# Third layer norm: more matmuls of ones ahead of, between and behind the turned halves

## The chip, the cores and the metric

The kernel runs on all 8 cores of one Trainium2 chip. Every core executes the same program on its own 128 rows of the input, and no core waits for another. A run's time is that of the core that ends last, in device microseconds; lower is better. Engines are named as in the profile: PE (TensorE, the matmuls), PEld (its weight loads), DVE (VectorE), ACT (ScalarE), POOL (GpSimd) and SP, which issues most of the transfers. In the profile one fp32 matmul of this program leaves two records, so seven matmuls of ones in the code are "x14" in a row. Words on a number of ones here mean records unless they say otherwise.

## The reference

Three blocks follow one another, each with a residual and with a layer norm ahead of it: cross attention with a context, a cosine attention with a gelu MLP, and a layer of 32 experts, of which each token uses the one with the largest router logit.

```python
x = x + _L0_xattn_ref(_layernorm(x), ctx_768, Wq, bq, Wk, bk, Wv, bv, Wo, bo)
x = x + _L0_attn_ref(_layernorm(x), W_Q, W_K, W_V, W_O, ln1_w, ln1_b, ln2_w, ln2_b, W1, b1, W2, b2)
x = x + _L0_ffn_ref(_layernorm(x), router_w, router_b, weights1, bias1, weights2, bias2)

# _L0_ffn_ref, on x_flat of 1024 x 512
logits = x_flat @ router_w.T + router_b
routed_idx = jnp.argmax(logits, axis=-1)
def expert_mlp(w1, b1, w2, b2):
    h = jax.nn.relu(x_flat @ w1 + b1)
    return jax.nn.relu(h @ w2 + b2)
y_all = jax.vmap(expert_mlp)(weights1, bias1, weights2, bias2)
out_flat = y_all[routed_idx, jnp.arange(n)]
```

## The kernel before

A core holds its 128 tokens on the 128 partitions. Each engine has its own instruction list, written out by hand, and semaphores tie the lists together. Nothing is reordered by a scheduler, so the order of a list is the order of the code.

Most products are made from a rounded high part and a low remainder of each operand (`mm3`, lines 794 to 796). The high parts are casts on ACT (line 432 for the expert weights) and the low parts are subtractions on POOL (line 222) or DVE (line 472).

At each boundary between stages stands a layer norm. The third one lies between the MLP's last product (`mlp_down(3)`, two halves of 256 columns) and the router. DVE adds the product to the residual (lines 702 and 706), takes the sums of each half (475), merges them (479), adds the epsilon (488) and subtracts the mean from each half of `xn` (712). PE then turns `xn` in four pieces of 128 columns (`turn_tokens`, line 804), two for each half: the left half after the first subtraction, the right half after the second. ACT copies the left half out of PSUM (444) and rounds it (446); DVE does the same for the right half (714, 716). Then come the router's four matmuls (1050) and the experts' first products (1065).

While DVE works on the norm, PE has nothing to compute. The code fills a part of that time with matmuls of a tile of ones on itself, whose result nobody reads (`keep_warm`, line 815). They stand in PE's list like any other matmul: what follows them starts after them. At the third norm there are `KEEP_WARM - 4` = 7 of them, 14 records, all ahead of the turning. The first two norms of the main path have 11 matmuls each, 22 records, in the same place.

Of the kernel before, what the change touches and what calls it, by code (L numbers as in the profile page):

```python
# [26 lines left out]
WARM_UP, KEEP_WARM = 9, 11  # L27
# [13 lines left out]
def build(nc, x, ctxT, Wq, Wk, Wv, Wo, WQK, WV, WO, W1, W2, E1, E2, e2, columns, rows, consts, out):  # L41
    from contextlib import ExitStack
    with ExitStack() as ctx:
# [77 lines left out]
        bank = [ps[:, 512 * i:512 * (i + 1)] for i in range(8)]  # L121
# [667 lines left out]
        def _(pe):  # L789
# [8 lines left out]
            def pair(f):  # L798
                return [f(0), f(1)]

            def turn_tokens(sem, n, left, right):
                for k in range(KD):
                    pe.wait_ge(S["ln_out"], 2 * n + k // 2 + 1)
                    ins = turn((left, right)[k // 2][:, k * P:(k + 1) * P], xn[:, k * P:(k + 1) * P], ident)
                    if k % 2 == 1:
                        ins.then_inc(S[sem], 1)
# [4 lines left out]
            def keep_warm(n, b):  # L811


                for _ in range(n):
                    mm(bank[b][:, 0:P], ones[:], ones[:], start=True, stop=True)  # L815
# [104 lines left out]
            def turn_input():  # L920
                pe.wait_ge(S["cst_in"], 16)
                turn_tokens("xT_mm", 0, bank[4], bank[4])
# [25 lines left out]

            keep_warm(KEEP_WARM, 2)
            turn_tokens("t_mm", 1, bank[1], bank[3])  # L950
            pe.wait_ge(S["wqk_in"], 16)
            for kind in range(2):
# [59 lines left out]

            keep_warm(KEEP_WARM, 1)
            turn_tokens("t_mm", 3, bank[5], bank[6])

            def mlp_up(gq):
# [25 lines left out]
                    mlp_up(gq + 1)  # L1042
                mlp_down(gq)

            keep_warm(KEEP_WARM - 4, 0)
            turn_tokens("t_mm", 4, bank[0], bank[6])
            pe.wait_ge(S["fT_act"], 5)
            pe.wait_ge(S["fT_dve"], 5)
            for k in range(KD):
# [125 lines left out]
```

## Time and profile before

| what | value |
|---|---|
| median of 3 runs | 189.71 us |
| the runs | 188.93, 195.31 and 189.71 us |
| time of the profiled execution | 188.19 us |
| its span on the slowest core (core 3) | 186.2 us |
| spans of the 8 cores | 177.1 to 186.2 us |
| busy share of PE on the page | 91% |

The span runs from a core's first instruction to its last; 2.0 us of the profiled execution's time lie outside it. The clock in the profile is the one granted to TensorE: 1.00 stands for 2.4 GHz and 0.50 for 1.2 GHz. Times in rows are microseconds from the start of that core's span.

### The profile page before, as it was taken

What the parts mean: (1) busy time and instruction counts of PE and PEld (TensorE: products, weight loads), DVE (VectorE), ACT (ScalarE), POOL (GpSimd) and SP (SyncE); (2) the same over time, 40 slices, a digit from 0 to 9 for tenths busy, and PEclk for the clock granted to TensorE, in tenths of its full rate; (3) what the DMA queues carried; (4) which work ended last, traced back from release to release, by engine and by line L of the source; (5) the groups of instructions that cost most, each with busy time, mean ns of one, the idle gap of its engine ahead of it and who ended that gap; (6) DMA issues with size and microseconds to landing.
All of it is one profiled execution on the core that took longest, in us unless ns stands there. A gap on an engine that the chain in (4) does not pass through costs nothing.

```text
span 186.1 us, 3160 instructions; the slowest of 8 cores (177.1 to 186.2 us)
## 1 busy us (share of the span) xinstructions
PE 169.9 (91%) x1256; PEld 138.3 (74%) x1256; DVE 112.7 (61%) x222; ACT 92.0 (49%) x146; POOL 114.8 (62%) x86
## 2 busy tenths in 40 slices
PE   7399999989998998897997999977899999999993
PEld 7278956867675888775987988965777788877772
DVE  0380774524557454899983324747929679779941
ACT  2420726243476348891277576975065677740000
POOL 0010892199225899004808999999597797999200
PEclk9999999999999999999999999999789999999999
DMA  4999999400515009319784399999998994000001
GB/s 128 256 310 294 299 325 348 178 0 4 185 48 190 35 7 324 127 21 370 289 308 166 104 340 342 310 340 326 340 391 299 373 282 169 0 0 4 0 0 56
DMA packets 7118, 36.68 MB, mean 197 GB/s; under 512 B 800, under 2 KB 1312, under 8 KB 3264
## 3 DMA queue, kind: packets, MB, share of 16 engines
q1 hardware_dynamic: 6672, 35.70, 56.0%
q10 hardware_dynamic: 432, 0.79, 1.4%
q8 instruction: 10, 0.16, 0.4%
q14 instruction: 4, 0.03, 0.1%
HBM read 36.22 MB, written 0.26 MB: 196 GB/s over the span
## 4 chain that ended last, share of the span: by engine, by line
PE 45%; DVE 22%; POOL 13%; DMA 9%; ACT 5%; issue 4%; DVEq 0%; POOLq 0%
PE psum L1065 13%; POOL split_arena L222 9%; DVE split_arena L472 8%; PE psum L794 6%; PE psum L796 5%; PE psum L795 5%; DMA plain_arena<-E 5%; DMA plain_arena<-ctxT 3%; DVE split_arena L760 2%; PE psum L861 2%; PE psum L873 2%; PE psum L822 2%; PE psum L827 2%; PE psum L828 2%; POOL split_arena L219 2%
## 5 line engine op out<-in xcount | busy, mean ns | idle before, releaser
L222 POOL TENSOR_TENSOR split_arena<-plain_arena,split_arena 128x512 fp32r<-128x512 f32 (+1 forms) x49 | 89.5, 1859 | 18.3 <-DVE plain_arena L637 11.5
L472 DVE TENSOR_TENSOR split_arena<-plain_arena,split_arena 128x512 fp32r<-128x512 f32 (+2 forms) x31 | 43.1, 1414 | 25.1 <-ACT split_arena L440 11.0
L794 PE MATMUL psum<-split_arena 128*128 128x512 f32 (+1 forms) x120 | 45.7, 381 | 2.7 <-DVE split_arena L472 1.2
L795 PE MATMUL psum<-split_arena 128*128 128x512 f32 (+1 forms) x120 | 43.4, 362 | 0.0
L796 PE MATMUL psum<-split_arena 128*128 128x512 f32 (+1 forms) x120 | 43.4, 362 | 0.0
L432 ACT CAST split_arena<-plain_arena 128x2048 fp32r<-128x2048 f32 x16 | 30.6, 1910 | 12.1 <-PE psum L1065 5.3
L794 PEld LDWEIGHTS psum<-split_arena 128*128 128x128 f32 x120 | 22.6, 188 | 11.5 <-issue 3.2
L796 PEld LDWEIGHTS psum<-split_arena 128*128 128x128 f32 x120 | 22.6, 189 | 3.7
L795 PEld LDWEIGHTS psum<-split_arena 128*128 128x128 f32 x120 | 22.7, 189 | 2.9
L1065 PE MATMUL psum<-split_arena 128*128 128x512 f32 x96 | 24.8, 414 | 0.0
L1065 PEld LDWEIGHTS psum<-split_arena 128*128 128x128 f32 x96 | 18.7, 198 | 4.7 <-issue 0.8
L232 POOL TENSOR_SCALAR plain_arena<-plain_arena,exp_recips 128x512 f32<-128x512 f32 x16 | 10.8, 694 | 16.7 <-DVE exp_recips L522 16.7
L1022 PEld LDWEIGHTS psum<-plain_arena 128*128 128x128 f32 x128 | 14.7, 192 | 0.7 <-issue 0.5
L1022 PE MATMUL psum<-plain_arena 128*128 128x128 f32 x128 | 14.8, 275 | 0.3 <-ACT plain_arena L386 0.3
L331 ACT ACTIVATE plain_arena<-psum,minus_max 128x512 f32<-128x512 f32 x16 | 10.8, 688 | 8.7 <-DVE minus_max L527 8.7
L760 DVE SCALAR_TENSOR_TENSOR split_arena<-psum,constant_columns,split_arena 128x256 fp32r<-128x256 f32 x32 | 13.0, 477 | 0.1
L226 POOL TENSOR_TENSOR rstd<-rstd,minus_half 128x1 f32<-128x1 f32 x5 | 2.8, 563 | 16.0 <-DVE rstd L488 16.0
L815 PE MATMUL psum<-ones 128*128 128x128 f32 x76 | 11.2, 311 | 1.0 <-POOL ones L250 1.0
L219 POOL TENSOR_SCALAR split_arena<-plain_arena 128x512 fp32r<-128x512 f32 (+2 forms) x7 | 7.8, 1114 | 6.5 <-DMA plain_arena<-ctxT 5.9
L815 PEld LDWEIGHTS psum<-ones 128*128 128x128 f32 x76 | 10.6, 225 | 1.0 <-POOL ones L250 1.0
L527 DVE TENSOR_REDUCE minus_max<-psum 128x1 f32<-128x512 f32 x16 | 10.1, 682 | 1.8 <-PE psum L861 1.8
L873 PE MATMUL psum<-constant_columns,plain_arena 128*128 128x128 f32 x64 | 8.6, 277 | 0.6 <-POOL plain_arena L232 0.6
(118 smaller groups left out, 192.4 us busy)
## 6 DMA issues: line engine op xcount, KB each, us to landing
plain_arena<-E SPq DMA_DIRECT2D x16, 1024.0 KB, 9.1
plain_arena<-W SPq DMA_DIRECT2D x8, 1024.0 KB, 5.9
plain_arena<-WO SPq DMA_DIRECT2D x2, 1024.0 KB, 11.3
plain_arena<-WV SPq DMA_DIRECT2D x2, 1024.0 KB, 10.0
plain_arena<-ctxT SPq DMA_DIRECT2D x6, 256.0 KB, 9.9
plain_arena<-Wq SPq DMA_DIRECT2D x1, 1024.0 KB, 11.1
plain_arena<-Wo SPq DMA_DIRECT2D x1, 1024.0 KB, 15.2
plain_arena<-Wk ACTq DMA_DIRECT2D x3, 256.0 KB, 7.3
```

Of the source, the lines that this page charges most:

```text
L219: return g.tensor_scalar(dst, src, 1.0, 1.0, ALU.mult, ALU.mult)
L222: return g.tensor_tensor(dst, src, hi.bitcast(F32), ALU.subtract)
L432: a.copy(ex[j][:, 0], ex_raw[j]).then_inc(S["ex_hi"], 1)
L472: return d.tensor_tensor(dst, src, hi.bitcast(F32), ALU.subtract)
L760: ins = d.scalar_tensor_tensor(out=hid[i % 4][:, :, e], in0=idx.unsqueeze(1).to_broadcast([P, 2, P]), scalar=enum[:, 4 * i + e:4 * i + e + 1],
L794: mm(dst, w[1], m[0], start=first, stop=False)
L795: mm(dst, w[0], m[1], start=False, stop=False)
L796: return mm(dst, w[0], m[0], start=False, stop=last)
L815: mm(bank[b][:, 0:P], ones[:], ones[:], start=True, stop=True)
L873: ins = turn(RING[n % 4][:, r * P:(r + 1) * P], probs[:, 4 * g + r, kc * P:(kc + 1) * P], ident)
L1022: ins = mm(UP[gq][:, c * P:(c + 1) * P], w1_raw[gq][:, k, c * P:(c + 1) * P], fT[:, k], start=i == 0, stop=i == KD - 1)
L1065: ins = mm(UP[i % 4], xT[:, sx, k], ex[j][:, se, k], start=se == 1 and k == 0, stop=sx == 1 and k == KD - 1)
```

## The change

`turn_tokens` gets a parameter for ones between its two halves, which is 0 in all its other calls. At the third norm the ones ahead of the turning become 11 matmuls (22 records), three matmuls (six records) come between the left and the right half, and two (four records) behind the right half, ahead of PE's wait for the copies that the router needs. The new ones between and behind write bank 7, which the router writes next. Nothing else moves.

```diff
-            def turn_tokens(sem, n, left, right):
+            def turn_tokens(sem, n, left, right, between=0):
                 for k in range(KD):
+                    if k == 2:
+                        keep_warm(between, 7)
                     pe.wait_ge(S["ln_out"], 2 * n + k // 2 + 1)
                     ins = turn((left, right)[k // 2][:, k * P:(k + 1) * P], xn[:, k * P:(k + 1) * P], ident)
...
-            keep_warm(KEEP_WARM - 4, 0)
-            turn_tokens("t_mm", 4, bank[0], bank[6])
+            keep_warm(KEEP_WARM, 0)
+            turn_tokens("t_mm", 4, bank[0], bank[6], 3)
+            keep_warm(2, 7)
             pe.wait_ge(S["fT_act"], 5)
             pe.wait_ge(S["fT_dve"], 5)
```

PE's list at the third norm in the kernel before, in matmuls of the code: the last product of the MLP, the ones, the four turned pieces, the router and the first expert.

```order
334 L796 MATMUL psum<-split_arena 128x256
335 L815 MATMUL psum<-ones 128x128 x7
336 L804 MATMUL psum<-constant_columns,plain_arena 128x128 x4
337 L1050 MATMUL psum<-bias_columns,plain_arena 128x32 x4
338 L1065 MATMUL psum<-split_arena 128x512 x12
```

The same place in the changed kernel, where the lines below the new code have moved by two or three.

```order
334 L796 MATMUL psum<-split_arena 128x256
335 L817 MATMUL psum<-ones 128x128 x11
336 L806 MATMUL psum<-constant_columns,plain_arena 128x128 x2
337 L817 MATMUL psum<-ones 128x128 x3
338 L806 MATMUL psum<-constant_columns,plain_arena 128x128 x2
339 L817 MATMUL psum<-ones 128x128 x2
340 L1053 MATMUL psum<-bias_columns,plain_arena 128x32 x4
341 L1068 MATMUL psum<-split_arena 128x512 x12
```

Four more matmuls stand ahead of the left half, and three of ones now separate the two halves; the router follows two more.

## Rows read from the trace of the kernel before

**Rows 1.** Cores: span of each, mean granted clock of TensorE.
```profile
core 0: 182.9 us, clock 0.981
core 1: 185.3 us, clock 0.982
core 2: 177.7 us, clock 1.000
core 3: 186.2 us, clock 0.991
core 4: 177.1 us, clock 1.000
core 5: 186.1 us, clock 0.991
core 6: 179.8 us, clock 0.999
core 7: 183.2 us, clock 0.990
```
**Rows 2.** Timeline, core 3, third norm: start, length, engine, line [idle before <-releaser].
```profile
126.54 1.72 PE L815 MATMUL psum<-ones 128*128 128x128 f32 x14
...
127.97 1.85 DVE L712 TENSOR_SCALAR plain_arena<-plain_arena,bn_mean_var 128x256 f32<-128x256 f32 x2
...
128.61 0.44 PE L804 MATMUL psum<-constant_columns,plain_arena 128*128 128x128 f32 x2 [0.35 <-DVE plain_arena L712]
...
129.88 0.44 PE L804 MATMUL psum<-constant_columns,plain_arena 128*128 128x128 f32 x2 [0.84 <-DVE plain_arena L712]
...
130.93 1.05 PE L1050 MATMUL psum<-bias_columns,plain_arena 128*128 128x32 f32 x8 [0.61 <-DVE plain_arena L714]
```
**Rows 3.** Windows, core 3: busy PE, PEld, DVE, ACT, POOL; granted clock; DMA share, GB/s.
```profile
132.00:136.50 4.50, 4.50 (x15) 3.56 (x15) 3.56 (x8) 0.07 (x1) 2.91 (x1) 0.62 1.00 344
```
**Rows 4.** Timeline, first norm, core 3: the 22 ones.
```profile
70.17 2.62 PE L815 MATMUL psum<-ones 128*128 128x128 f32 x22
```
**Rows 5.** Chain that ended last, core 3: first step on DVE behind the norm.
```profile
164.02 1.13 DVE plain_arena L747 x4
```
**Rows 6.** Timeline, router's start in cores 2 and 6.
```profile
125.15 1.05 PE L1050 MATMUL psum<-bias_columns,plain_arena 128*128 128x32 f32 x8 [0.61 <-DVE plain_arena L714]
...
125.79 1.05 PE L1050 MATMUL psum<-bias_columns,plain_arena 128*128 128x32 f32 x8 [0.61 <-DVE plain_arena L714]
```
**Rows 7.** Timeline, POOL around the norm in core 3, then in core 1.
```profile
118.41 11.27 POOL L222 TENSOR_TENSOR split_arena<-plain_arena,split_arena 128x512 fp32r<-128x512 f32 x7
...
129.78 0.59 POOL L226 TENSOR_TENSOR rstd<-rstd,minus_half 128x1 f32<-128x1 f32 x1 [3.37 <-DVE rstd L488]
```
**Rows 8.** Timeline, core 1, third norm.
```profile
128.14 2.04 PE L815 MATMUL psum<-ones 128*128 128x128 f32 x14
...
129.62 0.60 DVE L712 TENSOR_SCALAR plain_arena<-plain_arena,bn_mean_var 128x256 f32<-128x256 f32 x2
...
130.02 0.70 PE L804 MATMUL psum<-constant_columns,plain_arena 128*128 128x128 f32 x4
```
**Rows 9.** Chain that ended last, core 1: start, length, engine, line.
```profile
128.34 1.84 PE psum L815 x14
...
131.33 1.05 PE psum L1050 x8
```
**Rows 10.** Timeline, core 7, third norm.
```profile
126.07 1.72 PE L815 MATMUL psum<-ones 128*128 128x128 f32 x14
...
127.91 0.70 PE L804 MATMUL psum<-constant_columns,plain_arena 128*128 128x128 f32 x4
...
129.21 1.05 PE L1050 MATMUL psum<-bias_columns,plain_arena 128*128 128x32 f32 x8 [0.61 <-DVE plain_arena L714]
```
**Rows 11.** Core 1 ahead of the norm: PE's gap in the timeline, then windows.
```profile
122.86 0.58 PE L794 MATMUL psum<-split_arena 128*128 128x256 f32 x1 [4.33 <-DVE split_arena L472]
...
122.00:129.00 7.00, 6.14 (x29) 6.15 (x30) 2.50 (x5) 1.96 (x2) 4.41 (x4) 0.51 1.01 337
```

## The prediction

> **What bounds the kernel now.** I read the list of cores first, because the time is that of the last core. Cores 3 and 5 end last, at 186.2 and 186.1 us, core 1 follows at 185.3 and core 7 at 183.2; cores 2 and 4 are 8.5 and 9.1 us ahead of core 3 [rows 1]. So there are three cores within 0.9 us of each other at the end, and an edit counts for the time only through them. The mean clocks tell a second thing: cores 2 and 4 were granted the full clock all the time, and every late core was not.
>
> Next comes the timeline of core 3 over the third norm [rows 2]. PE runs its 14 ones, then sits idle for 0.35 us until DVE has the left half, for 0.84 us until it has the right half, and for 0.61 us until DVE has copied the right half out of PSUM. All three gaps are on the way to the end: the norm is a chain from DVE to PE to DVE to PE. The windows of the same core behind it show a mean granted clock of 0.62 over 4.5 us [rows 3]. With two levels only, 1.00 and 0.50 (2.4 and 1.2 GHz), that is 4.5 x 0.38 / 0.5 = 3.4 us at the lower level, and 4.5 x 0.38 = 1.7 us of PE's work lost. The fall came with no other gap of PE since the norm, so the thin stretch of the norm is what stands ahead of it. That loss is the largest thing that more ones could give back.
>
> Does it reach the end? The chain of waits of core 3 leaves PE behind the norm only at 164.02 us [rows 5], so PE is the bound for 33 us behind it and cannot hide a slow stretch of its own. A second reading of it: from the start of the router to the end of the span core 3 takes 186.2 - 130.9 = 55.3 us [rows 1, 2]. Core 6, with a mean clock of 0.999, takes 179.8 - 125.8 = 54.0 us, and core 7 as much, 183.2 - 129.2 = 54.0 us [rows 1, 6, 10]. Core 2 takes 177.7 - 125.15 = 52.5 us [rows 1, 6]. I take 1.3 us as what core 3 and its twin, core 5, would get back, between 0 and 2.8.
>
> The last view is the same place in core 1, which looks different. There the subtraction of both halves takes 0.60 us instead of 1.85, and the four turned pieces run in one row of 0.70 us with no idle time ahead of them [rows 8]. The difference is POOL's: in core 3 it runs subtractions of 128x512 right through the norm, in core 1 it had been idle for 3.37 us [rows 7]. DVE's right half waits beside POOL's work in core 3, and does not in core 1. Core 7 is of core 1's kind [rows 10]. And the chain of waits of core 1 runs through the 14 ones themselves, 1.84 us of it [rows 9]. In such a core, ones are already what PE is late with.
>
> **The change part by part.** The price of one record of ones comes from the first norm, where 22 of them take 2.62 us, and from the third, where 14 take 1.72 us [rows 4, 2]: 8 more cost 0.90 us, 0.112 us each. At half the clock it would be twice that.
>
> *Eight more ahead of the left half, 0.90 us.* In core 3 the 14 ones have all been issued by 126.54 + 14 x 0.112 = 128.11 us, and the left half starts at 128.61 [rows 2], so 0.50 us of the 0.90 are covered by PE's idle time and the left half starts 0.40 us later, at 129.01. What hangs on the left half alone is ACT's copy and rounding, which are not what PE waits for: the router's start is released by DVE's copy of the right half [rows 2].
>
> *Six between the halves, 0.67 us.* In core 3 they start behind the left half's two records, at 129.01 + 0.22 = 129.23, and are through by 129.90. The right half started at 129.88 when DVE released it [rows 2]. So the cover is used up exactly and the cost is 0 in core 3: 14 ones more, 1.57 us, in 0.50 + 1.05 us of idle time. In core 1 there is no such cover. The left half follows the ones at once, and DVE had both halves by 130.22 us [rows 8]. Left at 130.02 + 0.90 = 130.92, right at 130.92 + 0.22 + 0.67 = 131.81 instead of 130.24: 1.57 us late. In core 7 the ones are out by 126.07 + 1.57 = 127.64 and the left half starts at 127.91 [rows 10], so 0.27 us are covered and the right half is 1.30 us late.
>
> *Four behind the right half, 0.45 us.* They start 0.22 us behind the right half's start, and the router starts 130.93 - 129.88 = 1.05 us behind it in core 3, and about as much in core 7 (129.21 - 128.13) [rows 2, 10]. The cover is 0.83 us, so they cost nothing; without that cover they would cost 0.45 us.
>
> *The clock.* The new records fill the gaps of 0.35 and 0.84 us and most of the last 0.61 us with work. I expect the clock of cores like 3, 5 and 0 to stay at 1.00 behind the norm. It is not proved by a row that this is enough; the nearest thing is that core 6 held its clock (0.999 on average) through a norm with the same 0.61 us gap ahead of the router [rows 1, 6], which says that the case is a near one.
>
> *What is queued behind.* On PE the wait for the copies moves with the right half. Behind it stand the router and all of the experts; DVE's logits and maximum, its choice of expert and with them POOL's next low parts all follow the router. So in core 1 and core 7 everything moves by 1.57 and 1.30 us. Nothing catches up, since PE is on the chain of core 1 from the ones on.
>
> **The sum**, core by core in the profiled execution. Core 3: 186.2 - 1.3 + 0.0 = 184.9. Core 5: 186.1 - 1.3 = 184.8. Core 7: 183.2 + 1.3 = 184.5. Core 1: 185.3 + 1.6 = 186.9, taken as 186.8 since ones that ran at the lower clock at the head of the row leave a little uncertainty. Core 1 ends last, and the span goes from 186.2 to 186.8: a gain of 1.3 us in two cores turned into a loss of 0.6 us in the time. On the profiled execution's own 188.19 us that is 188.8 us. That execution is 1.5 us under the median of the runs shown; of the four times, 188.19, 188.93 and 189.71 lie together and 188.93 is their middle. I set the forecast at 188.93 + 0.6 = 189.5 us.
>
> **The rivals.** *Rival 1, the regained clock decides.* If the core that ends last is of core 3's kind, with POOL at work and a fall of the clock behind the norm, and no core of core 1's kind is within 1.5 us of it, the time falls by 1.3 us, to 187.6. For it: two of the three last cores are of this kind. Against it: core 1 is 0.9 us behind them at most, and 0.9 - 1.57 is below zero. Which cores get their transfers late changes from one execution to the next, and with it the kind.
>
> *Rival 2, slower: the ones run at the lower clock.* Core 1 was idle for 4.33 us ahead of its last product and then ran 7 us at a mean of 0.51 [rows 11]. That stretch ended at the head of its ones. If it ends some 2 us later, the 14 more take 14 x 0.224 = 3.1 us instead of 1.57, with no cover. From 188.93 that is 192.0 us if the core ends last. It decides as soon as the lower clock covers the ones in the last core. Against it: the row of core 1 has its 14 ones in 2.04 us, only 0.32 more than at full clock [rows 8], so it was over there by the third or fourth.
>
> *Rival 3, the change does not do what it is built for.* The clock falls behind the norm in spite of the ones. Core 3 then stays at 186.2 and core 1 still goes to 186.8: the time is again 189.5, by another road.
>
> *Rival 4, more load, less clock.* More work on PE could itself make the chip lower the clock. One more stretch of 3.4 us at 0.50 in the last core is 1.7 us [rows 3], 190.6 in all. No row speaks for it: each fall seen here follows a thin stretch of PE. The Trainium skill, "TensorE: Matmul & The Clock Gate", section "Seeing it yourself", says that a die with three or more cores in dense matmuls is held at 13/16 of the clock; by that alone, an estimate with its figure and the 33 us of PE behind the norm, such a hold would cost 33 x (16/13 - 1) = 7.6 us. The trace does not agree: all eight cores run matmuls together, and their mean clocks are 0.98 to 1.00.
>
> **How the numbers follow.** Forecast 0.50; rival 1 0.27; rival 2 0.10; rival 3 0.09; rival 4 0.02; the rest 0.02. The forecast and rival 3 give 189.5, with 0.6 us of spread between runs either way. The range takes in rival 1 and the lower half of rival 2: 187.3 to 191.4. A change of 2%, 3.8 us, is about what a measurement of this kernel can tell from none. None of the cases reaches it from its own price; the part of rival 2 and 4 with a late core at the same time gives 0.05 for slower, and 0.03 is left for faster.
>
> **What would show it.** In the changed trace, in cores with POOL at work through the norm: the left half some 0.4 us later against the first of the ones (2.47 instead of 2.07 us behind it), the right half at the same distance (3.34 us), the router 1.05 us behind that, and the clock 1.00 behind the norm. In cores with an idle POOL: the distance from the first of the ones to the router 4.4 us instead of 3.14 in core 7, with PE busy all the way to the right half, and no shorter time from the router to the end (54.0 us). The prediction is wrong if cores of the second kind are gone from the late ones, if the right half doesn't move in them, or if the clock still falls right behind the norm in the first kind.

## The result: slower by about 0.6% in two of three sets, with most cores faster

| | before | changed |
|---|---|---|
| first set, median of 24 runs each, pairs near 0.84 included | 188.81 us | 193.2 us |
| first set, ratio and 95% interval | | 1.0106 [1.0062, 1.0149] |
| first set, mean of the 16 and 12 runs under 192 us | 188.17 us | 189.34 us |
| second set (`changed_third`), ratio | | 1.0062 [1.0001, 1.0124] |
| second set, mean of the 5 and 7 runs under 192 us | 188.48 us | 189.76 us |
| a set under another clock (`changed_again`, told of below), ratio | | 0.9986 [0.9948, 1.0024] |

The ratios leave out the runs in which one or more pairs of neighbouring cores had a mean clock near 0.84 (12 of 24 changed and 8 of 24 of before in the first set, 7 of 14 and 16 of 21 in the second, so their number is not shown to be the change's doing) and those over 1.5% above the fastest of their kernel.

The 1.0106 of the first set is too high for what the change costs. One run of before took 185.24 us, and 1.5% above it is 188.02 us, under which only six of the 16 runs in the third row lie; of the changed kernel's 12, nine lie within 1.5% of their fastest. The means of all 16 and 12 differ by 1.18 +- 0.41 us, which is 0.6%, and those of the second set by 1.28 +- 0.37 us.

The median of 193.2 us is outside the range given, and the cost of 0.6% is twice the forecast 0.3%. Runs list the span of every core, and these tell more than the time. Over all runs under 192 us, in the sets without the long stretches near 0.81 told of below (the first set's runs of before list no cores and are not among the 54, which are from the second set and three others on other chips):

| mean over runs | before, 54 runs | changed, 19 runs |
|---|---|---|
| time | 188.50 +- 0.10 us | 189.50 +- 0.23 us |
| span of the last core | 186.54 us | 187.48 us |
| span of the first core | 178.5 us | 177.1 us |
| span over all cores | 182.70 us | 182.08 us |
| cores with a mean clock over 0.996 | 86 of 432 | 88 of 152 |

So the change does what it is built for, since nearly three times as large a share of the cores keeps the full clock and the mean core is 0.6 us faster. The last core is 0.9 us slower, and the time is the last core's. Put in order of their spans, the five earliest cores are faster and the three latest slower.

The list of cores of the changed kernel's first profile. Cores 4 and 5 are a pair near 0.84 and serve for nothing here.

```profile
core 0: 182.6 us, clock 1.000
core 1: 177.0 us, clock 1.000
core 2: 177.6 us, clock 0.997
core 3: 187.3 us, clock 0.991
core 4: 194.0 us, clock 0.842
core 5: 192.9 us, clock 0.840
core 6: 179.5 us, clock 1.000
core 7: 186.7 us, clock 0.981
```

The timeline of its core 0 at the third norm, a core with POOL at work through it; these lines answer to [rows 2].

```profile
124.25 2.62 PE L817 MATMUL psum<-ones 128*128 128x128 f32 x22
...
125.68 1.85 DVE L712 TENSOR_SCALAR plain_arena<-plain_arena,bn_mean_var 128x256 f32<-128x256 f32 x2
...
126.70 0.38 PE L806 MATMUL psum<-constant_columns,plain_arena 128*128 128x128 f32 x2
...
126.92 0.83 PE L817 MATMUL psum<-ones 128*128 128x128 f32 x6
...
127.59 0.44 PE L806 MATMUL psum<-constant_columns,plain_arena 128*128 128x128 f32 x2
...
128.63 1.05 PE L1053 MATMUL psum<-bias_columns,plain_arena 128*128 128x32 f32 x8 [0.16 <-DVE plain_arena L714]
```

Left half 2.45 us behind the first of the ones (2.07 before), right half 3.34 us (3.34 before), router 4.38 us (4.39 before). The gaps of 0.35 and 0.84 us are gone, the last one is 0.16 instead of 0.61, and the router is not late.

The windows of the same core, from the norm's ones on; before, core 3 had 0.62 behind its norm [rows 3].

```profile
124.00:128.60 4.60, 4.47 (x40) 4.25 (x38) 3.64 (x9) 2.68 (x3) 3.94 (x4) 1.00 1.01 333
128.60:138.60 10.00, 9.97 (x45) 7.63 (x46) 7.68 (x16) 4.85 (x6) 7.30 (x2) 1.00 0.97 347
```

The granted clock is 1.00 in both. The timeline of core 7 of the same execution, where POOL is idle at the norm; these lines answer to [rows 8, 10, 11].

```profile
123.12 0.58 PE L794 MATMUL psum<-split_arena 128*128 128x256 f32 x1 [4.77 <-DVE split_arena L472]
...
128.41 2.64 PE L817 MATMUL psum<-ones 128*128 128x128 f32 x22
...
129.87 0.61 DVE L712 TENSOR_SCALAR plain_arena<-plain_arena,bn_mean_var 128x256 f32<-128x256 f32 x2
130.03 0.59 POOL L226 TENSOR_TENSOR rstd<-rstd,minus_half 128x1 f32<-128x1 f32 x1 [3.36 <-DVE rstd L488]
...
130.89 0.38 PE L806 MATMUL psum<-constant_columns,plain_arena 128*128 128x128 f32 x2
...
131.11 0.83 PE L817 MATMUL psum<-ones 128*128 128x128 f32 x6
...
131.78 0.38 PE L806 MATMUL psum<-constant_columns,plain_arena 128*128 128x128 f32 x2
...
132.77 1.05 PE L1053 MATMUL psum<-bias_columns,plain_arena 128*128 128x32 f32 x8 [0.16 <-DVE plain_arena L714]
```

DVE has both halves at 129.87 + 0.61 = 130.48 us. PE turns the left one at 130.89 and the right one at 131.78. The router is 4.36 us behind the first of the ones, against 3.14 in core 7 of before [rows 10] and 3.19 in core 1. Those 1.2 us are the price. Core 3, the last but for the pair, is of the same kind and has a lower clock at the head of its ones: its router is 4.61 us behind the first of them.

```profile
128.73 2.89 PE L817 MATMUL psum<-ones 128*128 128x128 f32 x22
...
133.34 1.05 PE L1053 MATMUL psum<-bias_columns,plain_arena 128*128 128x32 f32 x8 [0.16 <-DVE plain_arena L714]
```

From the router to the end core 7 takes 186.7 - 132.8 = 53.9 us, against 54.0 in core 7 of before. The Trainium skill, "TensorE: Matmul & The Clock Gate", section "Step-by-step: what each phase is for", says that matmuls stay in the order of the program and only weight loads are pulled ahead; these rows agree, since the turned halves wait for ones that nobody reads.

### The profile page after: what moved, and what is told of

Its sections match the earlier page's. It is cut to its first block, busy times and chain, and to the rows that moved or that the text cites. A ratio compares the mean times of both kernels' runs of the same rounds, so it can differ in the third digit from the quotient of the medians.

```text
span 194.0 us, 3196 instructions; the slowest of 8 cores (177.0 to 194.0 us)
## 1 busy us (share of the span) xinstructions
PE 187.2 (96%) x1274; PEld 156.7 (81%) x1274; DVE 109.6 (56%) x222; ACT 92.2 (48%) x146; POOL 113.4 (58%) x86
## 4 chain that ended last, share of the span: by engine, by line
PE 79%; DMA 8%; DVE 5%; ACT 5%; POOL 1%; issue 1%; DVEq 0%
PE psum L1068 13%; PE psum L794 11%; PE psum L796 10%; PE psum L795 10%; PE psum L1024 9%; DMA plain_arena<-W 6%; PE psum L875 5%; PE psum L817 4%; PE psum L889 3%; PE psum L863 3%; DMA plain_arena<-ctxT 2%; PE psum L931 2%; PE psum L824 2%; DVE split_arena L472 2%; PE psum L829 2%; PE psum L830 2%
## 5 line engine op out<-in xcount | busy, mean ns | idle before, releaser
L222 POOL TENSOR_TENSOR split_arena<-plain_arena,split_arena 128x512 fp32r<-128x512 f32 (+1 forms) x49 | 88.4, 1834 | 24.7 <-DVE plain_arena L637 12.0
L472 DVE TENSOR_TENSOR split_arena<-plain_arena,split_arena 128x512 fp32r<-128x512 f32 (+2 forms) x31 | 40.8, 1334 | 26.8 <-ACT split_arena L440 14.1
L794 PE MATMUL psum<-split_arena 128*128 128x512 f32 (+1 forms) x120 | 48.8, 407 | 0.1
L795 PE MATMUL psum<-split_arena 128*128 128x512 f32 (+1 forms) x120 | 46.9, 391 | 0.0
L796 PE MATMUL psum<-split_arena 128*128 128x512 f32 (+1 forms) x120 | 46.8, 390 | 0.0
L794 PEld LDWEIGHTS psum<-split_arena 128*128 128x128 f32 x120 | 25.5, 213 | 8.2 <-issue 4.0
L796 PEld LDWEIGHTS psum<-split_arena 128*128 128x128 f32 x120 | 25.6, 213 | 3.8
L795 PEld LDWEIGHTS psum<-split_arena 128*128 128x128 f32 x120 | 25.6, 214 | 3.2
L1068 PE MATMUL psum<-split_arena 128*128 128x512 f32 x96 | 26.6, 437 | 0.0
L1068 PEld LDWEIGHTS psum<-split_arena 128*128 128x128 f32 x96 | 20.6, 219 | 4.8 <-issue 0.9
L1024 PEld LDWEIGHTS psum<-plain_arena 128*128 128x128 f32 x128 | 17.5, 223 | 0.8 <-issue 0.6
L1024 PE MATMUL psum<-plain_arena 128*128 128x128 f32 x128 | 17.7, 308 | 0.4 <-ACT plain_arena L386 0.4
L817 PE MATMUL psum<-ones 128*128 128x128 f32 x94 | 15.2, 331 | 1.0 <-POOL ones L250 1.0
L817 PEld LDWEIGHTS psum<-ones 128*128 128x128 f32 x94 | 14.5, 243 | 1.0 <-POOL ones L250 1.0
L875 PE MATMUL psum<-constant_columns,plain_arena 128*128 128x128 f32 x64 | 10.0, 309 | 0.3 <-POOL plain_arena L232 0.3
```

The costliest lines, as they stand in the source:

```text
L222: return g.tensor_tensor(dst, src, hi.bitcast(F32), ALU.subtract)
L472: return d.tensor_tensor(dst, src, hi.bitcast(F32), ALU.subtract)
L794: mm(dst, w[1], m[0], start=first, stop=False)
L795: mm(dst, w[0], m[1], start=False, stop=False)
L796: return mm(dst, w[0], m[0], start=False, stop=last)
L875: ins = turn(RING[n % 4][:, r * P:(r + 1) * P], probs[:, 4 * g + r, kc * P:(kc + 1) * P], ident)
```

## The experiments

All are one kernel with other numbers in three calls, beside runs of the kernel before on the same chip. In words, n / n / n are the records of ones ahead of the left half, between the halves and behind the right half: 14 / 0 / 0 before, 22 / 6 / 4 changed.

### The parts alone

```diff
+            keep_warm(11, 0)                              # ahead22: 22 / 0 / 0
+            turn_tokens("t_mm", 4, bank[0], bank[6])
...
+            keep_warm(7, 0)                               # between6: 14 / 6 / 0
+            turn_tokens("t_mm", 4, bank[0], bank[6], 3)
...
+            keep_warm(7, 0)                               # behind4: 14 / 0 / 4
+            turn_tokens("t_mm", 4, bank[0], bank[6])
+            keep_warm(2, 7)
```

> Only the eight more records ahead of the left half (22 instead of 14), none between the halves and none behind. Theory 1 (the ones are late work in the last core, whose POOL is idle at the norm and whose PE has no gap): 8 x 0.112 = 0.90 us, less up to 0.28 us of cover, so the time rises by 0.6 to 0.9 us, ratio 1.003 to 1.005. Theory 2 (more load on PE costs clock wherever the ones stand): eight of the fourteen-plus-four records, so about 8/18 of the 1.06%, ratio 1.005, and the behind-only kernel would rise too. Theory 3 (a clock that is regained behind the norm decides): ratio under 1.000.

Measured 0.9998 [0.9955, 1.004]; mean of seven runs 188.78 +- 0.41 us, against 188.20 +- 0.14 us over 24 runs of before in the same set. Core 4 ended last at 187.9 us. Its timeline:

```profile
124.77 0.58 PE L794 MATMUL psum<-split_arena 128*128 128x256 f32 x1 [4.68 <-DVE split_arena L472]
...
130.06 2.88 PE L817 MATMUL psum<-ones 128*128 128x128 f32 x22
...
132.77 0.60 PE L806 MATMUL psum<-constant_columns,plain_arena 128*128 128x128 f32 x4
...
133.98 1.05 PE L1052 MATMUL psum<-bias_columns,plain_arena 128*128 128x32 f32 x8 [0.61 <-DVE plain_arena L714]
```

The router comes 3.92 us behind the first of the ones, 0.7 us more than in core 1 of before, and the four such cores of this profile show 3.66 to 3.92. The mechanism is there; its size, 0.3 to 0.4% of the time, is within the interval of the ratio, which is no evidence for it.

> Only the six records between the halves (14 ahead as before, none behind). Theory 1: in the last core both halves are ready together, so the right half is 6 x 0.112 = 0.67 us late with no cover, ratio 1.003 to 1.004; in cores with POOL at work through the norm the six lie in the gap of 0.84 us and cost nothing. Theory 2 (load): ratio about 1.0035 as well. Theory 3 (regained clock): under 1.000.

Measured 0.9998 [0.9965, 1.003]. No core of its profile had an idle POOL, so it told nothing of the cores that should pay.

> Only the six records between the halves, again: the first set gave 0.9998 from eight runs, and in its profile no core had an idle POOL at the norm. Theory: a core with an idle POOL has its router 3.14 + 6 x 0.112 = 3.8 us behind the first of the ones instead of 3.14, so where such cores end last the ratio is 1.002 to 1.004; cores with a busy POOL stay at 4.38 us. If the first figure was right for the last core too: 0.998 to 1.001, and a late core with an idle POOL stays at 3.14 to 3.2 us.

Measured 1.0022 [0.9981, 1.0064]. Core 5, which ended last at 187.9 us:

```profile
130.08 1.94 PE L817 MATMUL psum<-ones 128*128 128x128 f32 x14
...
131.96 0.44 PE L806 MATMUL psum<-constant_columns,plain_arena 128*128 128x128 f32 x2
...
132.23 0.83 PE L817 MATMUL psum<-ones 128*128 128x128 f32 x6
...
132.90 0.38 PE L806 MATMUL psum<-constant_columns,plain_arena 128*128 128x128 f32 x2
...
133.89 1.05 PE L1052 MATMUL psum<-bias_columns,plain_arena 128*128 128x32 f32 x8 [0.61 <-DVE plain_arena L714]
```

3.81 us from the ones to the router, and 3.77 to 3.89 in all four late cores: the six cost them 0.6 us, as expected.

> Only the four records behind the right half. Theory 1: covered by the 0.61 us gap ahead of the router in every core, so ratio 1.000 within 0.002. Theory 2 (load costs wherever the ones stand): 4/18 of 1.06%, ratio 1.0024. Theory 3 (clock regained with little): slightly under 1.000, and no fall of the clock behind the norm in the trace.

Measured 0.9941 [0.9888, 0.9994], better than expected, from five kept runs. A sixth, left out at 188.83 us, brings the mean to 187.56 +- 0.33 us, against 188.20. Its profile gives no reason for a gain. Its windows of core 0, in which the four records have filled the last gap:

```profile
129.00:136.00 7.00, 7.00 (x23) 5.80 (x23) 4.12 (x11) 0.50 (x2) 4.20 (x1) 0.51 1.01 334
```

The clock falls all the same, in four of its eight cores. It was run twice more.

> The kernel with only the four behind the right half again; it gave 0.9941 from five runs. Theory 1 with the clock: the four are covered in every core and keep some cores at 1.00 behind the norm, ratio 0.992 to 1.000. If 0.9941 was the draw of a small sample: 0.998 to 1.002.

> Only the four records behind the right half, a third time. Its two profiles show the clock falling behind the norm in four and in one of eight cores, against three of eight before, so nothing seems regained, and its records are covered. Expected 0.998 to 1.002; if 0.9941 was real, 0.991 to 0.997.

Too few runs were kept in either (one and two) for a ratio; the times were 186.37 us in the first and 188.37 us on average in the second. The mean of all ten runs under 192 us of the three sets, the two left out at 188.83 and 189.71 us with them, is 187.81 +- 0.34 against 188.50 +- 0.10 us. A gain is neither shown nor excluded; that the four cost nothing is shown, as each of the three profiles has a late core with 3.14 us from ones to router, as before.

### None, more, and the other mixtures

```diff
+            keep_warm(0, 0)                               # no_ones: 0 / 0 / 0
+            keep_warm(15, 0)                              # double_dose: 30 / 12 / 4
+            turn_tokens("t_mm", 4, bank[0], bank[6], 6)
+            keep_warm(2, 7)
...
+            keep_warm(5, 0)                               # ahead10_behind4: 10 / 0 / 4
+            turn_tokens("t_mm", 4, bank[0], bank[6])
+            keep_warm(2, 7)
...
+            keep_warm(7, 0)                               # between6_behind4: 14 / 6 / 4
+            turn_tokens("t_mm", 4, bank[0], bank[6], 3)
+            keep_warm(2, 7)
```

> No ones at all at the third norm. Theory 1 says of the last core that its 14 ones were just covered (left half at 130.02 us where DVE had it at 129.96), so taking them away gains at most 0.3 us there; but PE then stands idle for 2 us, and I expect the clock to fall to 0.50 behind the norm in most cores, 1.3 to 1.7 us each, so the ratio is 1.005 to 1.01. A rival in which ones only cost: ratio under 1.000.

Measured 1.0043 [0.9998, 1.0089], just under the expectation's lower end. All eight runs without a pair near 0.84 have a mean of 189.65 +- 0.48 us against 188.20 +- 0.14 us. The windows of core 0 from its norm on:

```profile
123.50:131.00 7.50, 6.68 (x21) 5.45 (x22) 6.07 (x13) 0.22 (x1) 5.55 (x5) 0.54 0.99 328
```

That is 3.4 us of PE's work lost. The clock falls in six of eight cores behind or within the norm, two of them with an idle POOL; in the other kernels' undisturbed profiles without ones ahead of the last product none of 35 such cores has a fall there. No core of those eight runs had a mean clock over 0.996. The ones ahead help to keep the clock; that they save time in all is likely, though the ratio's interval just reaches 1.

> 30 records ahead, 12 between, four behind: 28 more on the way to the right half than before, 14 more than the changed kernel. Theory 1: in a core with an idle POOL at the norm the router comes 28 x 0.112 - 0.3 = 2.8 us later than before, in a core with a busy POOL 28 x 0.112 - 1.35 = 1.8 us later; nothing is regained beyond what the changed kernel regains. Ratio 1.009 to 1.014, and 0.008 above the changed kernel's. If ones are hidden somewhere behind the norm (another bound takes over), it is as the changed kernel's within 0.003.

Measured 1.0133 [1.0056, 1.021]. Core 0, last at 187.9 us:

```profile
128.10 3.51 PE L817 MATMUL psum<-ones 128*128 128x128 f32 x30
...
131.44 0.38 PE L806 MATMUL psum<-constant_columns,plain_arena 128*128 128x128 f32 x2
131.66 1.50 PE L817 MATMUL psum<-ones 128*128 128x128 f32 x12
...
133.00 0.38 PE L806 MATMUL psum<-constant_columns,plain_arena 128*128 128x128 f32 x2
133.22 0.61 PE L817 MATMUL psum<-ones 128*128 128x128 f32 x4
...
133.99 1.05 PE L1053 MATMUL psum<-bias_columns,plain_arena 128*128 128x32 f32 x8 [0.16 <-DVE plain_arena L714]
```

5.89 us from ones to router, in every core of the profile, with POOL idle or not: 1.5 us over the changed kernel, where 1.8 us over the kernel before had been expected of cores with a busy POOL (1.5 measured) and 2.8 of the others (2.7). Nothing behind the norm hides ones that are on the way.

> The changed kernel a third time. It gave 1.0106 first and 0.9986 beside a set of runs of before in which all cores had stretches of 10 to 23 us at a granted clock near 0.81. In the first set no core that was not disturbed from end to end had them. If this set is like the first, Theory 1 gives: last core 1.3 to 1.57 us later where it is of core 1's kind, ratio 1.003 to 1.008, with the mean over all cores lower than before's. If those stretches are there again: 0.995 to 1.003.

Measured 1.0062 [1.0001, 1.0124], in the band of the theory. Its last core is core 6, at 188.5 us. The chain of waits of that core:

```profile
130.35 2.45 PE psum L817 x22
132.81 0.22 PE psum L806 x2
133.02 0.67 PE psum L817 x6
133.69 0.23 PE psum L806 x2
133.93 0.02 issue
133.95 0.44 DVE plain_arena L714
134.39 0.14 issue
134.52 1.05 PE psum L1053 x8
```

The chain runs through all 28 ones, 3.12 us; in core 1 of before it was 1.84 us [rows 9]. The time between is DVE's and POOL's work no longer, but PE's own.

> Ten records ahead instead of 14, none between, four behind. In a core of core 1's kind whose first ones still run at 0.50 the left half was 0.06 us late with 14 ahead, so ten gain under 0.1 us there. Gap ahead of the left half 0.35 + 0.45 = 0.8 us. Theory 1: the same as behind4 within 0.003 if the clock holds, 0.005 more if it falls oftener behind the norm.

Only two runs were kept, 188.64 us on average, and no ratio; the five runs of before beside them have 188.48 us. The profile shows 3.15 us from ones to router in late cores, as with 14, so four ones fewer ahead gain them nothing.

> The changed kernel without its eight more ahead: 14 ahead, six between, four behind. Cores with an idle POOL: router 3.8 us behind the first of the ones, 0.55 us earlier than in the changed kernel; cores with a busy POOL: 4.38 us, and the clock at 1.00 behind the norm in most of them. Ratio 1.000 to 1.004, 0.003 to 0.006 under the changed kernel's. Rival, that the clock behind the norm matters for the last core: 0.994 to 0.999.

Measured 1.0036 [0.9997, 1.0076]: late cores have 3.77 us, no fall behind the norm in any core. Against the changed kernel's 4.33 to 4.36 us where the clock is full the eight ahead cost 0.6 us, and the six between the other 0.6.

Which part keeps the clock can now be counted. Of the cores with POOL at work through the norm, the clock fell behind it in:

| kernel | fell | of |
|---|---|---|
| before, behind4 (three profiles), ahead22, ahead10_behind4 (none between) | 13 | 29 |
| between6 (two profiles), between6_behind4, changed (two), double_dose (six or more between) | 1 | 30 |

The six between the halves do it, by the gap of 0.84 us that they fill [rows 2]. The eight more ahead are not needed for it, and neither they nor the four behind do it alone: 2 of 4 such cores of `ahead22` fell, and 6 of 15 of the three profiles of `behind4`. The gap alone does not decide either, since 16 of the 29 kept the clock with it, cores 2, 4 and 6 of before among them.

### Ones ahead of the MLP's last product

Most late cores stand idle for 2.2 to 5.2 us there. These kernels put ones into that gap, with the norm as before (in `early14_behind4` with four behind, in `early14_changed` as in the changed kernel). `changed_again` is the changed kernel itself.

```diff
                 if gq + 1 < MLP_G:
                     mlp_up(gq + 1)
+                else:
+                    keep_warm(7, 7)                       # early14; 11 in early22, 15 in early30
                 mlp_down(gq)
```

> The changed kernel as it is, once more, beside the same runs of before as the next three. Its parts gave 0.9998, 0.9998 and 0.9941, which do not add up to 1.0106. If the parts add, this is 0.994 to 0.999. If the cost of the fourteen records appears only when they stand together (1.57 us in the last core, of which either part alone shows little because the last core changes), it is 1.004 to 1.008. If the first figure holds, 1.0106.

> The kernel before, with 14 more records of ones ahead of the MLP's last product, where late cores stand idle for up to 4.8 us, and its 14 at the norm unchanged. Theory 1: late cores pay nothing for them, cores that have no gap there pay 1.57 us but are 8 us ahead. The stretches at 0.50 ahead of the norm become fewer, so the last core gains 0 to 1.7 us: ratio 0.991 to 1.000. Theory 2 (load costs wherever the ones stand): 14/18 of 1.06%, ratio 1.008.

> As the one with 14, with 30 records (3.36 us) ahead of the MLP's last product. Theory 1: a gap of 4.3 us is left with 1.0 us, so the clock should hold through the last product even in the latest cores: they gain 1.7 to 3.4 us, ratio 0.985 to 0.995, as far as cores with a gap of 1.0 us, which now pay 2.3 us, do not become the last. Theory 2: ratio 1.015 and more.

> 14 records ahead of the MLP's last product and four behind the right half, 14 at the norm as before. Theory 1: the two gains are of different stretches of the clock and add: ratio 0.986 to 0.994. Theory 2: 1.01.

Measured 0.9986 [0.9948, 1.0024] for `changed_again`, 1.0000 [0.9961, 1.0039] for `early14`, 1.0067 [1.0022, 1.0113] for `early30` and 0.9997 [0.9957, 1.0038] for `early14_behind4`. In this set the profiles of all four kernels have long stretches of a third clock level, and the runs of before have the same low mean clocks (0.92 to 0.98 in every core). A window of core 3 of the changed kernel, with a granted clock of 0.82:

```profile
109.00:124.50 15.50, 15.50 (x92) 14.35 (x91) 6.33 (x4) 10.88 (x15) 15.50 (x9) 0.82 0.98 311
```

PE is so much later before the last product that its gap there is 1.4 us at most, and no core of the four profiles has a fall to 0.50 at it; core 3 of `early14` has one behind its norm. What the set says of the question is little: 30 ones cost 0.7% where no gap is left. Why the changed kernel costs nothing there, though its late cores have 4.33 us from ones to router and those of `early14` 3.14 us, is open; 1.2 us would be 0.6%, outside the interval.

> The kernel with 14 records ahead of the MLP's last product, again, since the first set was taken while every core had long stretches near 0.81 (it gave 1.0000). If the gap of late cores ahead of that product is what brings the fall to 0.50 there, one fall in the last core becomes rarer: ratio 0.992 to 0.999, fewer stretches that begin between 121 and 126 us. If 14 records are too few against gaps of 3.3 to 5.2 us: 0.998 to 1.003.

Two runs were kept, 188.00 us on average, and no ratio. In the profile core 6 has a gap of 3.03 us left behind the 14 ones and a mean clock of 1.000. Every core with a gap over 3 us and no ones in it lost one stretch there or two, so the ones can hold the clock.

> 22 records (2.5 us) ahead of the MLP's last product, the norm as before. Gaps of 3.3 to 5.2 us are left with 0.8 to 2.7 us. Same theory: ratio 0.988 to 0.997 if the falls there go, cores with a gap of 1.0 us or none pay 1.5 to 2.5 us and end at 184 at most. If another core becomes the last: 1.000 to 1.004.

Measured 0.998 [0.9883, 1.0077]. The falls ahead of the norm are gone, but six of seven cores with POOL at work fall behind it, so core 1 is last at 187.2 us. Not told from no change.

> The changed kernel with 14 records ahead of the MLP's last product. If the falls ahead of the norm are what makes the last core one with an idle POOL, filling that gap should take a part of the change's cost away: ratio 0.996 to 1.003 instead of 1.006. If the cost stays in the last core whatever happens ahead of the norm: 1.006 to 1.010.

One run was kept, 190.62 us, and no ratio. Core 2 was last at 188.6 us with a gap of 3.08 us in spite of the ones, a fall of the clock there, and the full price at the norm. Cores 4 and 6 had 3.06 and 3.19 us left behind the ones and no fall. With core 6 of `early14_again`, the ones held the clock in three of four cores with over 3 us left. Neither ratio of the expectation is shown by one run.

No kernel here was shown to beat the kernel before.

## Why the prediction was wrong

- **The price of the ones: right.** 22 records took 2.62 us, the left half moved by 0.38 us (0.40 forecast) and the right half by 0.00 in core 0; the router of a core with an idle POOL comes 4.36 us behind the ones (4.4 forecast for core 7).
- **The price in core 1: right in kind, somewhat too high.** 1.57 us was forecast for it. Core 1's first ones ran at the lower clock, and late cores in that state show 4.55 to 4.61 us against its 3.19, so 1.4. Where the lower clock is over when the ones begin it is 4.33 to 4.36 us against 3.14, so 1.2.
- **The clock behind the norm: right, and too timid.** No core of the changed kernel's two profiles fell there, 0 of 14 undisturbed ones, against 3 of 8 before. The 1.3 us for cores like core 3 came out too: cores 5 and 7 of `changed_third`, with a busy POOL, take 54.0 and 53.9 us from router to end, against 55.3 us in cores 3 and 5 of before. The first core and the mean core are faster for it. As the nearest row for the clock the text named core 6 and one gap of it; cores 2, 4 and 6 of before kept the clock through all three gaps.
- **The sum: this is the step that failed.** "Core 1 ends last, and the span goes from 186.2 to 186.8": the price of core 1 was taken, and the 0.9 us by which it was behind core 3 was taken off. That 0.9 us was of one execution. Of the five undisturbed profiles of kernels that cost a core with an idle POOL nothing more (before, `behind4` three times, `ahead10_behind4`), three have such a core last, with nothing to take off, and in the other two the nearest is 0.9 and 0.6 us behind. Of the seven undisturbed profiles of kernels with other numbers of ones at the norm six have such a core last, but there the ones themselves, or in `no_ones` the clock, make it later. The runs of before have no traces; in 37 of 54 the last core's mean clock is under 0.985, like core 1's [rows 1], which fits without proving it, as core 0 of before has that too with a busy POOL. What the runs showed in place of 0.6 us: the last core's mean span rose by 0.94 us over all, by 1.2 in the second set's own comparison (187.7 against 186.5), and the times by 1.2 and 1.3 us in the two sets, twice the 0.6 us of the sum and the full price of a core with an idle POOL.
- **Rival 1** did not occur: cores whose clock is regained were not last in either profile. **Rival 2** was seen in part: in core 3 the 22 ones took 2.89 us at a head of lower clock, 0.3 us and not 1.5. Its 192.0 us also adds 3.1 us in core 1 without the 0.9 us that the sum takes off; reckoned as the sum is, it would have been 191.1. **Rival 3** is refuted by the clocks. **Rival 4**: more lower clock in the changed kernel than in before is not shown, yet "the trace does not agree" held for one execution only. In the set of `changed_again` the granted clock was 0.82 over 15.5 us in its core 3. The Trainium skill, "TensorE: Matmul & The Clock Gate", section "Seeing it yourself", gives 13/16 for a die with three cores in dense matmuls. These runs agree with the level, and not with the extent: cores 4 and 5 of the first profile were held there while cores 6 and 7 of the same die had mean clocks of 1.000 and 0.981.
- **The range** did not reach 193.2 us, because no case of it held runs with a pair of cores near 0.84, which were half of the changed kernel's. That the forecast of 189.5 us lies beside the 189.34 us of the other half is luck: its start of 188.93 us was 0.8 us above the 188.17 us of before, and its step of 0.6 us was 0.6 us too small.

That cores of the late kind fall behind because of their gap ahead of the last product is argued from the profiles; the kernels that fill the gap did not settle it.

## What to carry to other kernels

Work that only keeps an engine busy is free as long as something else makes the engine wait, and which wait that is can differ between cores of one execution: price it in the core that ends last, and in several executions, since a sum against the one order of cores that a profile happens to show takes off margins that are not there. Put such work where the wait is certain in every core, not where only a neighbour's contention makes it. Here the certain place is behind the right half, where it cost nothing but did not keep the clock either, so the place that helped and the place that was free were not the same. And read mean, first and last core beside the time: a change can help most cores and still cost.

## What the runs showed of the hardware

- DVE's subtraction of two halves of 128x256 took 0.61 us with POOL idle and 1.85 us with POOL at work on 128x512; the difference decides whether ones are free.
- In cores with POOL at work through the norm, a fall of the granted clock to 0.50 followed an idle gap of PE of 0.84 us between the turned halves in 13 of 29 cores, and with that gap filled in 1 of 30.
- Beside 1.00 and 0.50 there is a level near 0.81. Cores 4 and 5 of the changed kernel's first profile had it together, for 162 of their 194.0 and 192.9 us (0.84 on average); of the 352 runs that list their cores 127 have one, two or three such pairs, always out of cores 0 and 1, 2 and 3, 4 and 5, 6 and 7. In the set of `changed_again` all eight cores had it, for 5 to 25 us at a time.
- Gaps of over 3 us of PE ahead of the MLP's last product went with one stretch at 0.50 or two in every undisturbed core without ones there, and in one of four with 14 ones ahead of the rest of the gap.
